# The membership of an edge compared once and copied to four heads by ScalarE, VectorE's pieces in another order, edges from unit 33

## The chip, the cores and the metric

One core of a Trainium2 chip runs the whole layer. The metric is the device time of one execution in microseconds; of several executions the median is given.

## What is computed

A graph layer on 1250 nodes of 512 numbers and 20000 edges, in three stages. The middle one is what the change touches: attention over the graph's edges (4 heads of 128) and dense attention over all nodes (8 heads of 64) are computed side by side and added to x. Cut to that:

```
xn = layernorm(x)
# graph attention over edges and one self-loop a node
h = (xn @ W).reshape(n, 4, 128)
alpha = leaky_relu(a_src[src] + a_dst[dst] + a_edge, 0.2)
amax = segment_max(alpha, dst)
ex = exp(alpha - amax[dst])
att = ex / (segment_sum(ex, dst)[dst] + 1e-16)
out = segment_sum(h[src] * att, dst) + bias      # then batch norm
# dense attention
q, k = relu(xn @ Wq.T + bq), relu(xn @ Wk.T + bk)
attn = softmax(q @ k.T / (k.sum(-1) + eps))
x = x + out + (attn @ v) @ Wo.T + bo
```

Before it the nodes are normalised and projected; after it comes a mixture of ten experts with convolutions.

## The kernel before, in words

**Edges.** The edges and self-loops are sorted by target into windows of 32 nodes (WD). GpSimd scatters one record an edge (its target's number in the window, its source, four logits) into a table in memory, 167 scatters (L760); SyncE reads the sorted table back as `rec_all` (L721). 128 edges are a chunk, 4 chunks (NB) a batch; there are 52 batches (NG). GpSimd gathers each batch's source rows into one of four buffers `feats` (L773).

**What one batch g goes through.** `spread_logits` on VectorE: `mine` (L853) is 1 where edge p belongs to target d, written for all four heads (128x512); `other` (L856) is its complement scaled to a very low number; `logit` (L858) adds the gathered logits; `wide` (L861) is logits spread over targets. TensorE transposes it (`turn_wide`, L1202). `join_max` (L867 to L881) reduces it to a maximum a target and makes running shifts, the products `pairs` (L877) and the factor of the accumulator. TensorE transposes `mine` (`turn_mine`, L1210), ScalarE copies that out of PSUM (`membership`, L1056), TensorE carries the shifts to the edges (`to_edges`, L1218). VectorE forms the exponents (`exponents`, L889 to L891), ScalarE the weights (`weights`, L1067), VectorE the weighted membership (`show_weights`, L897), TensorE the sums (`sum_messages`, L1228) and VectorE accumulates them (`accumulate`, L909). SyncE stores them.

**Dense attention** goes in units, also called ticks: 30 to a head (three spans of 512, 512 and 256 queries by ten tiles of keys), 240 in all. In unit t TensorE computes the scores of unit t + 1 (L1181, L1182), the product of the maxima of the next head (`maximum_logits`, L1157, into one bank, so it waits until VectorE has reduced the one before with `maximum`, L825 or L827), the edges' products that fall on the unit, and last the product with the values of unit t - 1 (L1194). ScalarE computes the exponentials (L1050). Twice a head VectorE makes a low part (L814, L817). Every tenth unit ScalarE copies the sums out (`copy_sums`, L1041) when TensorE has ended a span.

**What sets the order.** Nothing is scheduled by a program: each engine's instructions are written out unit by unit, and batch g starts at unit `TICK_OF[g]`, which spreads 52 batches evenly from unit `FIRST_TICK` to `LAST_TICK`. A piece of a batch stands a fixed number of units later: spreading 1, transposing 3, joining 4, membership's transpose 4 and its copy 5, edges' product and exponents 6, weights and weighted membership 7, sums 9, accumulation 10, store 11. Within a unit each engine has its pieces in the order written. Each engine works through its own list and waits on semaphores.

Of the kernel before, what the change touches and what calls it, by code (L numbers as in the profile page):

```python
# [64 lines left out]
def rows(t):  # L65
    return P if t < NT - 1 else LAST


def layer(nc, a, out):
# [19 lines left out]
    with ctx:  # L89
# [371 lines left out]
        FIRST_TICK, LAST_TICK = 28, 222  # L461
# [13 lines left out]
        AT_TARGET, AT_EXPO, AT_WEIGHT, AT_SHOW, AT_SUM, AT_ADD, AT_PUT = 6, 6, 7, 7, 9, 10, 11  # L475

# [3 lines left out]
        with ExitStack() as s:  # L480
# [54 lines left out]
            other = sb("other", [P, NB, WD])  # L535
            logit = [sb(f"logit{b}", [P, NB, GH]) for b in range(2)]
# [3 lines left out]
            a_dst_c = sb("a_dst_c", [P, NC])  # L540
            run_max = sb("run_max", [P, NC + 1])
            shifts = sb("shifts", [P, NC + 1])
# [62 lines left out]
            s_got = [sem(f"features_{b}_gathered") for b in range(NF)]  # L605
            s_wide = sem("wide_logits_ready")
# [32 lines left out]
            with nc.Block() as block:  # L639
# [145 lines left out]
                def _(dve):  # L785
# [64 lines left out]
                    def spread_logits(g):  # L850
                        chunks = slice(g * NB, (g + 1) * NB)
                        b = g % 2
                        step(dve.tensor_tensor(mine[b].rearrange("p c h d -> p c (h d)"),  # L853
                                               number_hd[:].rearrange("p h d -> p (h d)").unsqueeze(1).broadcast_to([P, NB, P]),
                                               rec_all[:, chunks, 0:1].broadcast_to([P, NB, P]), ALU.is_equal))
                        step(dve.tensor_scalar(other[:], mine[b][:, :, 0, :], 1.0, -LOW, ALU.subtract, ALU.mult))  # L856
# [6 lines left out]
                    def join_max(g):  # L863
# [12 lines left out]
                        for j, v in enumerate((a_dst_c[:, chunks], shifts[:, after])):  # L876
                            ins = dve.tensor_tensor(pairs[b][:, :, j, :], v.unsqueeze(2).broadcast_to([P, NB, GH]),  # L877
                                                    quarter[:].unsqueeze(1).broadcast_to([P, NB, GH]), ALU.mult)
                        ins.then_inc(s_pair, 1)
# [13 lines left out]
                    def show_weights(g):  # L893
                        dve.wait_ge(s_wt, g + 1)
                        if g:
                            dve.wait_ge(s_sum, g)
                        dve.tensor_tensor(shown, mine[g % 2], all_targets(weight[:]), ALU.mult).then_inc(s_shown, 1)  # L897
# [72 lines left out]
                    for i in range(len(QK)):  # L970
# [5 lines left out]
                        if i == 1:  # L976
                            dve.wait_ge(s_ct, 1)
                            dve.tensor_copy(a_dst_c[:], mine_ps[:, 0:NC]).then_inc(s_ctc, 1)
# [7 lines left out]
                    for tick in range(TICKS):  # L986
                        h, u = tick // NU, tick % NU
                        for g in batches(tick, AT_EXPO):
                            exponents(g)
# [1074 lines left out]
```

## Time and profile before

| | |
|---|---|
| median of 3 runs | 1442.22 us (1440.45 to 1445.54) |
| the profiled execution, its own time | 1450.81 us |
| its span | 1449.1 us |
| mean granted TensorE clock | 0.9 |
| TensorE busy | 1231.8 us (85%) |
| VectorE busy | 798.5 us (55%) |
| ScalarE busy | 356.1 us (25%) |
| GpSimd busy | 496.2 us (34%) |

The loop of units runs from 281 to 910 us of the span. Busy time is what the profiler's records cover; the granted clock is a share of full speed. A row of the timeline has start, duration, engine, line, operation, result and operands, and in brackets how long the engine was idle before it and what ended that. A wait's releaser is inferred from semaphores.

### The profile page before, as it was taken

What the parts mean: (1) busy time and instruction counts of PE and PEld (TensorE: products, weight loads), DVE (VectorE), ACT (ScalarE), POOL (GpSimd) and SP (SyncE); (2) the same over time, 40 slices, a digit from 0 to 9 for tenths busy, and PEclk for the clock granted to TensorE, in tenths of its full rate; (3) what the DMA queues carried; (4) which work ended last, traced back from release to release, by engine and by line L of the source; (5) the groups of instructions that cost most, each with busy time, mean ns of one, the idle gap of its engine ahead of it and who ended that gap; (6) DMA issues with size and microseconds to landing.
All of it is one profiled execution on the core that took longest, in us unless ns stands there. A gap on an engine that the chain in (4) does not pass through costs nothing. (4 is left out here: it accounts for less than half of the span.)

```text
span 1449.1 us, 18393 instructions
## 1 busy us (share of the span) xinstructions
PE 1231.8 (85%) x6426; PEld 777.0 (54%) x6426; DVE 798.5 (55%) x1922; ACT 356.1 (25%) x757; POOL 496.2 (34%) x522
## 2 busy tenths in 40 slices
PE   2937898896999999999999999575999999999960
PEld 1513343343565565656556566222788778766640
DVE  6995456343676878678776876158400231133325
ACT  0100211132324333333423233331211020133330
POOL 2006777776234343433334341201300007411132
PEclk9967999798789999889989989796999999999985
DMA  9401322425356565656645565503111038289858
GB/s 356 167 30 37 92 75 68 102 42 159 99 150 164 138 170 147 162 144 166 160 115 131 153 122 94 187 19 88 31 44 44 23 23 284 40 272 321 290 157 190
DMA packets 128868, 190.36 MB, mean 131 GB/s; under 512 B 41948, under 2 KB 85644, under 8 KB 124760
## 3 DMA queue, kind: packets, MB, share of 16 engines
q1 hardware_dynamic: 98584, 115.24, 27.2%
q0 software_dynamic: 30192, 73.95, 20.3%
q8 instruction: 52, 0.85, 0.2%
q14 instruction: 40, 0.33, 0.1%
HBM read 148.13 MB, written 48.58 MB: 136 GB/s over the span
## 5 line engine op out<-in xcount | busy, mean ns | idle before, releaser
L1194 PE MATMUL summed<-prob,v_now 128*128 128x512 f32 (+1 forms) x480 | 244.2, 594 | 0.1
L760 POOL DMA_INDIRECT rec_table<-rec,row_i x167 | 167.9, 1006 | 160.4 <-issue 160.4
L1050 ACT ACTIVATE prob<-logits_mn 128x512 f32<-128x512 f32 (+1 forms) x240 | 125.1, 526 | 210.6 <-PE logits_mn L1182 209.0
L1181 PE MATMUL logits_mn<-q_twice,k_both 128*128 128x512 f32 (+1 forms) x240 | 176.4, 735 | 0.4 <-ACT prob L1050 0.4
L773 POOL DMA_INDIRECT xn_t<-feature_table,row_i x104 | 104.0, 1000 | 170.8 <-PE acc_ps L1228 146.2
L773 POOL DMA_INDIRECT feat_c<-feature_table,row_i x104 | 102.1, 982 | 157.2 <-PE acc_ps L1228 132.8
L825 DVE TENSOR_REDUCE part_max<-logits_nm 128x1 f32<-128x512 f32 x150 | 102.8, 685 | 66.6 <-PE logits_nm L1157 66.4
L1610 PE MATMUL up<-yn_t_hi,w_hi 128*128 128x512 f32 (+1 forms) x360 | 129.1, 359 | 0.0
L1610 PE MATMUL up<-yn_t_lo,w_hi 128*128 128x512 f32 (+1 forms) x360 | 128.3, 356 | 0.0
L1610 PE MATMUL up<-yn_t_hi,w_lo 128*128 128x512 f32 (+1 forms) x360 | 128.0, 356 | 0.0
L1157 PE MATMUL logits_nm<-k_both,q_twice 64*128 64x512 f32 (+1 forms) x226 | 98.2, 462 | 24.7 <-DVE part_max L825 21.3
L1264 PE MATMUL logits_mn<-xn_t,att_rc 128*128 128x512 f32 (+1 forms) x192 | 80.9, 579 | 43.5 <-PEq L452 30.1
L1182 PE MATMUL logits_mn<-q_max,k_one 65*128 65x512 f32 (+1 forms) x240 | 91.4, 381 | 0.0
L1194 PEld LDWEIGHTS summed<-prob,v_now 128*128 128x128 f32 x480 | 79.7, 207 | 20.5 <-issue 17.8
L1157 PEld LDWEIGHTS logits_nm<-k_both,q_twice 64*128 64x128 f32 x226 | 41.3, 196 | 90.5 <-issue 44.2
L1843 DVE TENSOR_TENSOR w_lo<-w_f,w_hi 128x1536 fp32r<-128x1536 f32 x10 | 17.6, 1756 | 127.1 <-ACT w_hi L1777 127.1
L1264 PEld LDWEIGHTS logits_mn<-xn_t,att_rc 128*128 128x128 f32 x192 | 39.5, 209 | 83.1 <-issue 65.1
L1576 POOL DMA_INDIRECT token_table<-yn,x_slot_i x20 | 21.6, 1080 | 169.4 <-DVE x_slot_i L1955 163.6
L909 DVE SCALAR_TENSOR_TENSOR rec<-rec,acc_scale,acc_ps 128x129 f32<-128x129 f32 x208 | 72.2, 347 | 8.8 <-PE acc_ps L1228 3.1
L1181 PEld LDWEIGHTS logits_mn<-q_twice,k_both 128*128 128x128 f32 x240 | 49.6, 207 | 50.9 <-issue 40.4
L1610 PEld LDWEIGHTS up<-yn_t_hi,w_lo 128*128 128x128 f32 x360 | 68.8, 191 | 10.9
L1610 PEld LDWEIGHTS up<-yn_t_hi,w_hi 128*128 128x128 f32 x360 | 68.8, 191 | 10.5
(346 smaller groups left out, 2063.4 us busy)
## 6 DMA issues: line engine op xcount, KB each, us to landing
w_x<-in_experts SPq DMA_DIRECT2D x21, 1025.0 KB, 8.0
acc_table<-rec SPq DMA_DIRECT2D x208, 64.5 KB, 3.1
w_keep<-in_experts SPq DMA_DIRECT2D x8, 1025.0 KB, 7.0
tok<-token_table SPq DMA_DIRECT2D x29, 256.0 KB, 7.6
q_two<-q_table SPq DMA_DIRECT2D x16, 320.0 KB, 6.8
token_table<-in_x SPq DMA_DIRECT2D x2, 2500.0 KB, 18.4
k_two<-k_table SPq DMA_DIRECT2D x16, 312.5 KB, 6.2
x<-in_x SPq DMA_DIRECT2D x6, 768.0 KB, 6.5
```

What stands on the lines that cost most here:

```text
L760: pool.indirect_dma_start(rec_table, bass.IndirectOffsetOnAxis(ap=row_i[:, c:c + 1], axis=0), rec[:, c, :], None, bounds_check=P * NC - 1, ...
L773: pool.indirect_dma_start(feats[g % NF][:, i, :], None, feature_table, bass.IndirectOffsetOnAxis(ap=src_i[:, c:c + 1], axis=0)).then_inc(s ...
L825: dve.tensor_reduce(part_max[:, t, j:j + 1], bank[:, 0:n], AX.X, ALU.max, negate=True).then_inc(s_max, 1)
L909: dve.scalar_tensor_tensor(out=acc[g % 2][:, i, :], in0=before, scalar=scale[:, c:c + 1], in1=acc_view(i), op0=ALU.mult, op1=ALU.add).then ...
L1050: act.activation(prob[0:rows(m), k % 3, 0:n], logits_mn[k % 2][0:rows(m), 0:n], ACT.Exp).then_inc(s_pr, 1)
L1157: ins = pe.matmul(bank[:, r * n:(r + 1) * n], q_twice[b][0:MD, (t + r) * P:(t + r + 1) * P], k_both[b][0:MD, at:at + n], start=True, stop= ...
L1181: pe.matmul(logits_mn[k % 2][0:rows(m), 0:n], k_both[b][:, cols], q_twice[b][:, at:at + n], start=True, stop=False)
L1182: pe.matmul(logits_mn[k % 2][0:rows(m), 0:n], k_one[b][:, cols], q_max[b][:, at:at + n], start=False, stop=True).then_inc(s_mn, 1)
L1194: pe.matmul(summed[:, 0:n], v_now[h % NS][0:rows(m), m, :], prob[0:rows(m), k % 3, 0:n], start=(m == 0), stop=(m == NT - 1)).then_inc(s_pv, 1)
L1264: ins = pe.matmul(logits_mn[bank][:, 0:n], w[:, k, m * P:(m + 1) * P], xn_t[:, k, at:at + n], start=(k == 0), stop=(k == KT - 1))
L1576: pool.indirect_dma_start(token_table, bass.IndirectOffsetOnAxis(ap=slot_i[:, r, t:t + 1], axis=0), yn[:, t, :], None, bounds_check=SLOTS - 1,
L1610: ins = pe.matmul(bank, w, x, start=start and n == 0, stop=stop and n == len(passes) - 1)
```

## The change

Four edits and the lines that they need:

1. `FIRST_TICK` goes from 28 to 33: the 52 batches are spread over 189 units instead of 194.
2. `mine` is no longer made by VectorE. It compares once into `near` (128 edges, 4 chunks, 32 targets), and ScalarE copies that out to the four heads two units into the batch (`copy_to_heads`). `turn_mine` and `show_weights` wait for the copy.
3. `a_dst_c` and `shifts` lie in one tensor, so that `pairs` is one product instead of two.
4. VectorE's pieces in a unit were: exponents, maximum, low part, accumulation, weighted membership, joining, spreading. They are now: accumulation, joining, maximum, low part, exponents, weighted membership, spreading.

```diff
-        FIRST_TICK, LAST_TICK = 28, 222
+        FIRST_TICK, LAST_TICK = 33, 222
...
+        AT_HEADS = 2
...
-            a_dst_c = sb("a_dst_c", [P, NC])
+            both = sb("a_dst_and_shifts", [P, 2, NC + 1])
+            a_dst_c = both[:, 0, 1:NC + 1]
...
-            shifts = sb("shifts", [P, NC + 1])
+            shifts = both[:, 1, :]
...
                     def spread_logits(g):
                         chunks = slice(g * NB, (g + 1) * NB)
                         b = g % 2
-                        step(dve.tensor_tensor(mine[b].rearrange("p c h d -> p c (h d)"),
-                                               number_hd[:].rearrange("p h d -> p (h d)").unsqueeze(1).broadcast_to([P, NB, P]),
-                                               rec_all[:, chunks, 0:1].broadcast_to([P, NB, P]), ALU.is_equal))
-                        step(dve.tensor_scalar(other[:], mine[b][:, :, 0, :], 1.0, -LOW, ALU.subtract, ALU.mult))
+                        if g >= 2:
+                            dve.wait_ge(s_copied, g - 1)
+                        dve.tensor_tensor(near[b][:], number_hd[:, 0:1, :].broadcast_to([P, NB, WD]),
+                                          rec_all[:, chunks, 0:1].broadcast_to([P, NB, WD]), ALU.is_equal).then_inc(s_near, 1)
+                        dve.wait_ge(s_near, g + 1)
+                        step(dve.tensor_scalar(other[:], near[b][:], 1.0, -LOW, ALU.subtract, ALU.mult))
...
-                        for j, v in enumerate((a_dst_c[:, chunks], shifts[:, after])):
-                            ins = dve.tensor_tensor(pairs[b][:, :, j, :], v.unsqueeze(2).broadcast_to([P, NB, GH]),
-                                                    quarter[:].unsqueeze(1).broadcast_to([P, NB, GH]), ALU.mult)
-                        ins.then_inc(s_pair, 1)
+                        dve.tensor_tensor(pairs[b][:], both[:, :, after].rearrange("p j c -> p c j").unsqueeze(3).broadcast_to([P, NB, 2, GH]),
+                                          quarter[:].unsqueeze(1).unsqueeze(1).broadcast_to([P, NB, 2, GH]), ALU.mult).then_inc(s_pair, 1)
...
                     def show_weights(g):
...
+                        dve.wait_ge(s_copied, g + 1)
...
                     for tick in range(TICKS):
                         h, u = tick // NU, tick % NU
-                        for g in batches(tick, AT_EXPO):
-                            exponents(g)
+                        for g in batches(tick, AT_ADD):
+                            accumulate(g)
+                        for g in batches(tick, AT_JOIN):
+                            join_max(g)
                         if h + 1 < MH and 1 <= u <= NM:
                             maximum(h + 1, u - 1)
                         if 2 <= h + 2 < MH and u in (10, 14):
                             low_part(h + 2, u // 14)
-                        for g in batches(tick, AT_ADD):
-                            accumulate(g)
+                        for g in batches(tick, AT_EXPO):
+                            exponents(g)
                         for g in batches(tick, AT_SHOW):
                             show_weights(g)
-                        for g in batches(tick, AT_JOIN):
-                            join_max(g)
...
+                    def copy_to_heads(g):
+                        act.wait_ge(s_near, g + 1)
+                        if g >= 2:
+                            act.wait_ge(s_shown, g - 1)
+                            act.wait_ge(s_mine, g - 1)
+                        act.copy(mine[g % 2], near[g % 2][:].unsqueeze(2).broadcast_to([P, NB, GH, WD])).then_inc(s_copied, 1)
...
                         for g in batches(tick, AT_WEIGHT):
                             weights(g)
+                        for g in batches(tick, AT_HEADS):
+                            copy_to_heads(g)
...
                         if g:
                             pe.wait_ge(s_mt, g)
                             pe.wait_ge(s_ex, g)
+                        pe.wait_ge(s_copied, g + 1)
```

What VectorE does around two batches that are three units apart, of the kernel before (units 130 and 131; `q_max` is a low part, `x<-x,edge_weight` the weighted membership, `part_max` the maximum):

```order
L827 TENSOR_REDUCE part_max<-logits_nm 128x2
L814 TENSOR_TENSOR q_max<-q_two,q_twice 64x1280
L897 TENSOR_TENSOR x<-x,edge_weight 128x512
L867 TENSOR_REDUCE chunk_max<-wide_t 128x4
L869 SCALAR_TENSOR_TENSOR run_max<-reset,run_max,chunk_max 128x4
L871 TENSOR_TENSOR shifts<-run_max,a_dst_c 128x4
L872 SCALAR_TENSOR_TENSOR shifts<-shifts 128x4
L877 TENSOR_TENSOR pairs<-a_dst_c,quarter 128x4x4
L877 TENSOR_TENSOR pairs<-shifts,quarter 128x4x4
L880 TENSOR_TENSOR acc_scale<-shifts 128x4
L881 SCALAR_TENSOR_TENSOR acc_scale<-acc_scale,reset 128x4
L825 TENSOR_REDUCE part_max<-logits_nm 128x1
```

The weighted membership and the joining both stand between two maxima. The same meeting of pieces in the changed kernel (units 166 and 167):

```order
L875 TENSOR_REDUCE chunk_max<-wide_t 128x4
L877 SCALAR_TENSOR_TENSOR run_max<-reset,run_max,chunk_max 128x4
L879 TENSOR_TENSOR a_dst_and_shifts<-run_max,a_dst_and_shifts 128x4
L880 SCALAR_TENSOR_TENSOR a_dst_and_shifts<-a_dst_and_shifts 128x4
L884 TENSOR_TENSOR pairs<-a_dst_and_shifts,quarter 128x32
L886 TENSOR_TENSOR acc_scale<-a_dst_and_shifts 128x4
L887 SCALAR_TENSOR_TENSOR acc_scale<-acc_scale,reset 128x4
L831 TENSOR_REDUCE part_max<-logits_nm 128x1
L904 TENSOR_TENSOR x<-x,edge_weight 128x512
L831 TENSOR_REDUCE part_max<-logits_nm 128x1
L861 TENSOR_TENSOR near<-number_hd,rec_all 128x128
```

The joining now stands ahead of the unit's maximum and the weighted membership behind it.

ScalarE's list around unit 40, before (`x<-mine_ps` is the copy of the membership's transpose, `raw<-summed` that of the sums):

```order
L1050 ACTIVATE prob<-logits_mn 128x512
L1041 COPY raw<-summed 128x512
L1056 COPY x<-mine_ps 128x512
L1050 ACTIVATE prob<-logits_mn 128x512
L1061 ACTIVATE acc_scale<-acc_scale 128x4
L1050 ACTIVATE prob<-logits_mn 128x512
L1067 ACTIVATE edge_weight<-expo 128x16
```

The membership's copy stands behind the copy of sums. And in the changed kernel:

```order
L1048 COPY raw<-summed 128x512
L1081 ACTIVATE edge_weight<-expo 128x16
L1057 ACTIVATE prob<-logits_mn 128x512
L1070 COPY x<-mine_ps 128x512
L1057 ACTIVATE prob<-logits_mn 128x512
L1075 ACTIVATE acc_scale<-acc_scale 128x4
L1064 COPY x<-near 128x512
L1057 ACTIVATE prob<-logits_mn 128x512
```

The weights' exponential stands behind the copy of sums here, and the new copy to the heads is last in its unit, ahead of the next exponential.

## Rows read from the trace of the kernel before

**Rows 1.** Windows: length, busy PE PEld DVE ACT POOL (xcount), TensorE's clock, DMA, GB/s

```profile
338.00:355.00 17.00, 4.23 (x15) 2.83 (x14) 2.88 (x6) 1.82 (x4) 9.48 (x10) 0.64 0.82 234
355.00:860.00 505.00, 483.76 (x3230) 302.24 (x3229) 381.84 (x1112) 165.60 (x368) 187.51 (x190) 0.90 0.57 145
```

**Rows 2.** Timeline around the first batch: start us, us, engine, line, operation, [idle before]

```profile
312.07 0.80 PE L1181 MATMUL logits_mn<-q_twice,k_both 128*128 128x512 f32 x1
...
314.02 0.79 PE L1181 MATMUL logits_mn<-q_twice,k_both 128*128 128x512 f32 x1
...
338.64 0.36 SPq L721 DMA_DIRECT2D rec_all<-rec_table  x1
...
338.84 0.58 PE L1181 MATMUL logits_mn<-q_twice,k_both 128*128 128x512 f32 x1
...
351.83 0.18 DVE L858 TENSOR_TENSOR logit<-xn_t,rec_all 128x16 f32<-128x16 f32 x1 [7.46 <-DMA xn_t<-feature_table,row_i]
...
352.88 1.09 PE L1202 MATMUL wide_t<-ident,x 128*128 128x128 f32 x4 [12.28 <-DVE x L861]
```

**Rows 3.** TensorE's waits from 355 to 860: us in total, times, longest us

```profile
PE logits_nm L1157 <- DVE part_max L825: 15.7, 20, 2.0
```

**Rows 4.** Timeline of units 129 to 139, and the window behind the wait

```profile
637.96 0.58 ACT L1041 COPY raw<-summed 128x512 f32<-128x512 f32 x1 [4.71 <-PE summed L1194]
...
638.44 0.22 ACT L1067 ACTIVATE edge_weight<-expo 128x16 f32<-128x16 f32 x1
...
639.07 0.68 DVE L897 TENSOR_TENSOR x<-x,edge_weight 128x512 f32<-128x512 f32 x1
...
639.67 0.68 DVE L867 TENSOR_REDUCE chunk_max<-wide_t 128x4 f32<-128x512 f32 x1
...
641.50 0.68 DVE L825 TENSOR_REDUCE part_max<-logits_nm 128x1 f32<-128x512 f32 x1
...
642.23 0.49 PE L1157 MATMUL logits_nm<-k_both,q_twice 64*128 64x512 f32 x1 [1.96 <-DVE part_max L825]
...
644.00:647.00 3.00, 3.00 (x36) 1.98 (x35) 2.20 (x6) 0.22 (x1) 0.78 (x1) 0.50 0.03 5
...
646.93 1.42 PE L1181 MATMUL logits_mn<-q_twice,k_both 128*128 128x512 f32 x1
...
651.26 1.42 PE L1181 MATMUL logits_mn<-q_twice,k_both 128*128 128x512 f32 x1
...
654.61 0.80 PE L1181 MATMUL logits_mn<-q_twice,k_both 128*128 128x512 f32 x1
657.56 0.80 PE L1181 MATMUL logits_mn<-q_twice,k_both 128*128 128x512 f32 x1
660.40 0.80 PE L1181 MATMUL logits_mn<-q_twice,k_both 128*128 128x512 f32 x1
662.78 0.80 PE L1181 MATMUL logits_mn<-q_twice,k_both 128*98 128x512 f32 x1
```

**Rows 5.** Timeline where ScalarE's copy of the membership is late

```profile
384.23 0.58 ACT L1041 COPY raw<-summed 128x512 f32<-128x512 f32 x1 [4.49 <-PE summed L1194]
...
385.36 1.06 PE L1218 MATMUL mine_ps<-pairs,x 128*128 128x8 f32 x8 [0.60 <-ACT x L1056]
```

**Rows 6.** Groups by line and form: count, busy us, mean ns, idle before

```profile
L909 DVE SCALAR_TENSOR_TENSOR rec<-rec,acc_scale,acc_ps 128x129 f32<-128x129 f32 x208 | 72.2, 347 | 8.8 <-PE acc_ps L1228 3.1
L861 DVE TENSOR_TENSOR x<-other,logit 128x512 f32<-128x512 f32 x52 | 36.1, 694 | 1.8
L853 DVE TENSOR_TENSOR x<-number_hd,rec_all 128x512 f32<-128x512 f32 x52 | 35.5, 682 | 0.1
L1056 ACT COPY x<-mine_ps 128x512 f32<-128x512 f32 x52 | 30.5, 586 | 16.6 <-PE mine_ps L1210 16.5
L856 DVE TENSOR_SCALAR other<-x 128x128 f32<-128x128 f32 x52 | 11.8, 228 | 1.8
L877 DVE TENSOR_TENSOR pairs<-shifts,quarter 128x16 f32<-128x16 f32 x52 | 8.8, 169 | 0.2
```

More of the change, by code:

```diff
@@ L535, in layer @@
             other = sb("other", [P, NB, WD])
+            near = [sb(f"near{b}", [P, NB, WD]) for b in range(2)]
             logit = [sb(f"logit{b}", [P, NB, GH]) for b in range(2)]
@@ L605, in layer @@
             s_got = [sem(f"features_{b}_gathered") for b in range(NF)]
+            s_near = sem("membership_ready")
+            s_copied = sem("membership_copied_to_heads")
             s_wide = sem("wide_logits_ready")
@@ L977, in _ @@
                             dve.wait_ge(s_ct, 1)
-                            dve.tensor_copy(a_dst_c[:], mine_ps[:, 0:NC]).then_inc(s_ctc, 1)
+                            dve.tensor_copy(a_dst_c, mine_ps[:, 0:NC]).then_inc(s_ctc, 1)
                             dve.tensor_copy(reset[:], mine_ps[:, NC:2 * NC]).then_inc(s_ctc, 1)
```

## The prediction

> **What bounds the kernel now.** I read the windows view first. Between 355 and 860 us, the part of the fused loop in which attention and the graph's edges run together, TensorE is busy for 483.76 of 505.00 us, VectorE for 381.84 and ScalarE for 165.60 [rows 1]. So TensorE bounds this stretch, and two things are left to win there: the 21.2 us in which it is idle, and its clock, granted at 0.90 on the mean. The clock has two levels, 1.0 and 0.5 (2.4 and 1.2 GHz), so a mean of 0.90 is 2 x 0.10 x 505 = 101 us at the lower one. The stretch before it, 338 to 355, is nearly empty: 4.23 us of TensorE in 17 [rows 1].
>
> The timeline shows what that hole is [rows 2]. TensorE waits 12.28 us for VectorE's first wide logits (L861), and VectorE waits 7.46 us for the first gathered features. These depend on the records, which SyncE can only read back at 338.64, when GpSimd's scatter has ended. Units of attention without edge work take 1.95 us (312.07 to 314.02) [rows 2].
>
> Next, where the idle time inside the loop comes from. The waits view names one pair above all: the maxima's product (L1157) waits 20 times, 15.7 us in all, for VectorE to have read the bank before (L825) [rows 3]. The timeline of one such place shows how: after a low part, VectorE does the weighted membership (639.07) and the joining of maxima (639.67) one behind the other, and only at 641.50 the maximum that TensorE waits for; it goes on at 642.23 after 1.96 us [rows 4]. Worse is what follows: the granted clock is 0.50 in 644 to 647, and a unit with one edge transposition takes 4.33 us (646.93 to 651.26) where the like of it takes 2.38 (660.40 to 662.78) [rows 4]. Half clock thus loses 1 - 2.38 / 4.33 = 45% of its time: 101 x 0.45 = 46 us. With the idle 21 us, 67 us of this stretch can be won at the most. The spell here lasts some 10 us, so 101 us are about ten of them.
>
> This happens where two batches are three units apart instead of four. With 52 batches from unit 28 to 222, ten of the 51 steps are threes. A second, smaller cause is ScalarE's order: the copy of sums (384.23) waits for a unit's last product, the membership's copy stands behind it, and the product to the edges waits 0.60 us (385.36) [rows 5].
>
> **The change, part by part.**
>
> Edges from unit 33. Nothing that the first batch waits for depends on the unit: the read-back stands five units later in SyncE's program, with no transfer between the two places, and it waited for the scatter until 338.64 anyway. The load of the output weights moves behind unit 31's transfers of sums and values; its only reader is the mixing after the loop. So the features come at 351.83 and the wide logits are ready at about 352.7, as before. TensorE meanwhile has five more units to do: it starts unit 36 at 338.84 + 5 x 1.95 = 348.6 instead of standing [rows 2]. Its next maxima's product, about 0.9 us into the unit (estimate: the score products are a little under half of the 1.95), waits for the maximum that VectorE has behind the first batch, so until 352.7 + 0.7 = 353.4. The hole shrinks from 12.8 (12.28 and the 0.5 us ahead of it) to 3.9 us: **-8.9 us**. The clock falls there as before; I take that as equal. The end is unchanged, since the last batch stays at unit 222.
>
> VectorE's work. The 128x512 comparison (682 ns) becomes a 128x128 one; two of 128x16 (169 ns) become one of 128x32 [rows 6]. From 169 ns at 16 elements and 682 at 512 the slope is 1.03 ns, so 285 ns for 128 elements and 186 for 32. Per batch 0.40 us and for the pair about 0.1 (an estimate below 2 x 169 - 186 = 152 ns, since two in a row overlap) are saved; 52 x 0.5 = 26 us of VectorE. By the nearest row in size, the tensor-by-scalar subtraction of 128 elements (228 ns) [rows 6], it would be 0.45 for the first and 29 us in all. The Trainium skill (VectorE: DVE Perf Modes, Mode 2×_2P) says that fp32 tensor_scalar can run at two results a cycle and fp32 tensor_tensor only at one; by it the 285 is right and the 228 is not. None of the 26 us lies on TensorE's path by itself; it counts where VectorE is late.
>
> ScalarE's work. 52 copies of 128x512: the nearest row is its copy of the membership's transpose, 586 ns from PSUM [rows 6]; from SBUF I take 0.6 us, 31 us in all, bounded by 228 ns below and the 694 ns of VectorE's 128x512 above. The Trainium skill (VectorE: DVE Perf Modes, The TRN2 errata) gives ScalarE 224 cycles and one per element from SBUF at 1.2 GHz, an estimate of 613 ns; by it the sum stays. ScalarE is a third busy, and an exponential has to be ready only a unit after its scores, so I cost the copies at nothing while that cover is there. What is queued behind a copy is the next exponential, and behind it TensorE's next-but-one scores: the first rival below.
>
> VectorE's order. The accumulation and the joining, whose inputs TensorE made in the unit before, now stand ahead of the unit's maximum; exponents, weighted membership and spreading stand behind it. VectorE's pieces are spreading 682 + 228 + 171 + 694 = 1.77 us before and 1.4 after, joining 1.83 (639.67 to 641.50) and 1.73, exponents 0.6, weighted membership 0.69, accumulation 4 x 347 = 1.39, maximum 0.68 a unit [rows 4, 6]. Three units that hold each piece once are 8.3 us before and 7.9 after. TensorE's own time for three units is 3 x 1.95 and the batch's products: 2 x 0.43 (2.38 - 1.95) for two transpositions, 0.9 for the edges' and 1.0 for the messages' (2.84 and 2.95 us against 1.95, 657.56 and 654.61) [rows 2, 4], 8.6 in all. So VectorE had 0.3 us of room at a step of three, less than one wait for the edges' product or one low part takes, and has 0.7 now; and the maximum no longer stands behind exponents that wait for TensorE's product of the same unit, nor behind the weighted membership and the joining together. Steps of three rise from ten to fifteen (189 / 51 = 3.7), but by this none of them should stop TensorE alone.
>
> What is late next. (a) The weights' exponential stands behind the copy of sums when a batch's seventh unit is a multiple of ten: in the trace the sums end and the weights come at 638.44 [rows 4]. The weighted membership then starts 1.4 us into the next unit, and now the joining and the maximum stand behind it: 1.4 + 0.7 + 1.7 + 0.7 = 4.5 us against about 2.8 allowed in the short units. That is new, at units 81, 111 and, milder, 181. (b) The membership behind the copy of sums [rows 5] stays at units 131 and 161. (c) In the short units (256 columns) four units give TensorE an estimated 7.9 us (four times 1.3, two thirds of 1.95, and 2.8 for the batch) and VectorE 5.8 + 4 x 0.65 = 8.4, so there it stays a little late. I count two spells for (a), two for (b), one for (c) and one unforeseen: six of the ten stay. Half clock goes from 101 to 60 us, its loss from 46 to 27; idle time from 21 to 13. **-27 us**.
>
> Sum: 8.9 + 27 = 36 us less than the profiled execution's 1450.8, so 1415. That execution was 8.6 us over the median of the runs shown; against 1442.2 the forecast is **1406 us**.
>
> **The rivals.**
>
> *The copies stop TensorE (slower).* ScalarE takes its instructions in order, and each copy first waits for VectorE's comparison, which stands at the end of its unit. If it comes over about 2 us late into the next unit, the exponential behind it misses TensorE's scores. Price: 0.6 us a batch, 31 us, less the 8.9 of the start: 1442 + 31 - 9 = 1464. For it: a wait of 0.60 us on ScalarE is seen to reach TensorE [rows 5]. Against: a unit with a copy gives ScalarE 0.6 + 0.2 + 0.6 = 1.4 of 2.4 us. Chance 0.10.
>
> *Fifteen close steps cost as much as ten did.* The shorter pitch eats what the order and the 26 us give, and only the start is won: 1442 - 9 = 1433. For it: ten threes went with about ten spells, and half again as many would lose 30 us more. Against: the balance of 7.9 to 8.6 above. Chance 0.18.
>
> *The order removes nearly all.* If (a) and (b) are absorbed too, one or two spells stay and a third of the idle time: 8.9 + 46 x 0.85 + 14 = 61, so 1382. Against: row 385.36, a cause that the change doesn't touch [rows 5]. Chance 0.17.
>
> *The start doesn't gain.* If the records come later still, or the five units are lost again behind the first batch, and the spells stay, nothing measurable changes. Chance 0.05.
>
> **How the numbers follow.** The forecast has 0.50: 1406. The range goes from the rival without spells, 1382, to the one that wins only the start, 1434, and leaves out the slower one and what lies beyond 1382. A measurement of this kernel tells 0.3% (4 us) from no change. Faster 0.50 + 0.18 + 0.17 = 0.85; same 0.05; slower 0.10.
>
> **What would show it.** TensorE's wait for the first wide logits or the maximum ahead of it near 4 us; the waits for L825's line well under 15.7 us; granted clock over the loop near 0.94; VectorE's busy time 26 us less and ScalarE's 31 more; the close steps (units 36, 47, 58, ...) without a spell, units 81 and 111 with one. Wrong, if the loop's clock is still 0.90, or if scores wait for exponentials behind the new copies.

## The result and the profile after

| | before | after |
|---|---|---|
| median of 4 runs each, us | 1443.88 (1440.45 to 1467.83) | 1401.22 (1392.97 to 1407.22) |
| ratio of after to before | | 0.9708, 95% interval 0.9637 to 0.9779 |
| the profiled execution, us (its span) | 1450.8 (1449.1) | 1404.42 (1402.3) |
| mean granted clock of the whole execution | 0.90 | 0.923 |

The kernel is 2.9% faster, and 1401.22 us lies 5 us below the forecast of 1406. The ratios and their intervals, here and below, leave out the executions that took over 1.5% longer than the fastest of the same kernel; the medians and ranges count every execution.

The page of after, its first part: busy time of each engine, its share of the span, instructions.

```profile
PE 1198.3 (85%) x6426; PEld 757.8 (54%) x6426; DVE 777.0 (55%) x1870; ACT 380.8 (27%) x809; POOL 495.5 (35%) x522
```

VectorE has 21.5 us less work than before (798.5), ScalarE 24.7 us more (356.1). The windows of after, in the columns of [rows 1]: the stretch around the first batch, the loop from 355 to 860, two stretches behind one wait and two around another like it.

```profile
336.00:353.00 17.00, 11.83 (x36) 5.65 (x34) 5.22 (x10) 7.73 (x13) 8.28 (x10) 0.95 0.72 214
355.00:860.00 505.00, 491.34 (x3597) 312.37 (x3595) 387.24 (x1156) 205.40 (x460) 196.49 (x200) 0.97 0.63 156
...
474.00:476.00 2.00, 1.07 (x9) 0.62 (x13) 1.08 (x5) 0.20 (x1) 0.00 (x0) 0.59 0.87 214
...
478.00:488.00 10.00, 10.00 (x33) 7.72 (x33) 6.21 (x20) 1.37 (x4) 3.69 (x4) 0.50 0.50 133
554.00:558.00 4.00, 1.99 (x25) 1.50 (x28) 3.64 (x13) 1.77 (x6) 0.00 (x0) 1.00 0.99 325
558.00:562.00 4.00, 4.00 (x49) 3.25 (x37) 3.56 (x11) 0.75 (x3) 2.39 (x3) 1.00 0.37 101
```

Against the same 505 us of before [rows 1], TensorE is idle for 13.7 us instead of 21.2, and its mean clock is 0.97 instead of 0.90: 2 x 0.03 x 505 = 30 us at the lower level instead of 101. The loop now ends at 859, so this window holds all of what is left of it; in the 48 us of before's loop that lie beyond the window TensorE was never idle and the clock stood at 1.00, so there was nothing to win there.

TensorE's waits of after in that stretch, in the columns of [rows 3].

```profile
PE logits_nm L1173 <- DVE part_max L831: 8.9, 9, 2.0
...
PE logits_nm L1173 <- DVE part_max L833: 1.0, 2, 0.6
PE mine_ps L1235 <- ACT x L1070: 0.9, 2, 0.6
```

L1173 and L831 are the lines of [rows 3] with their new numbers. Before had no wait of the second kind (L833) there. So the waits for the maxima fall from 20 times and 15.7 us to 11 times and 9.9 us, though the close steps have risen from ten to fifteen.

The timeline of after around the first batch and in unit 82, as in [rows 2] and [rows 4].

```profile
338.53 0.36 SPq L727 DMA_DIRECT2D rec_all<-rec_table  x1
...
347.28 0.80 PE L1197 MATMUL logits_mn<-q_twice,k_both 128*128 128x512 f32 x1
...
351.49 0.20 DVE L866 TENSOR_TENSOR logit<-xn_t,rec_all 128x16 f32<-128x16 f32 x1 [4.74 <-DMA xn_t<-feature_table,row_i]
...
353.01 0.79 PE L1173 MATMUL logits_nm<-k_both,q_twice 64*128 64x512 f32 x1 [4.69 <-DVE part_max L833]
...
471.10 0.58 ACT L1048 COPY raw<-summed 128x512 f32<-128x512 f32 x1 [5.11 <-PE summed L1210]
471.58 0.22 ACT L1081 ACTIVATE edge_weight<-expo 128x16 f32<-128x16 f32 x1
...
471.83 0.69 DVE L904 TENSOR_TENSOR x<-x,edge_weight 128x512 f32<-128x512 f32 x1 [1.61 <-ACT edge_weight L1081]
...
472.44 0.68 DVE L875 TENSOR_REDUCE chunk_max<-wide_t 128x4 f32<-128x512 f32 x1
...
474.19 0.68 DVE L831 TENSOR_REDUCE part_max<-logits_nm 128x1 f32<-128x512 f32 x1
...
474.93 0.79 PE L1173 MATMUL logits_nm<-k_both,q_twice 64*128 64x512 f32 x1 [2.00 <-DVE part_max L831]
```

The records come back at 338.53, as before (338.64), and TensorE, which stood for 12.28 us then, now has units 31 to 35 to do and stands for 4.69. In unit 82 ScalarE's copy of sums holds the weights' exponential back until 471.58; VectorE stands 1.61 us for it, and the weighted membership (L904), the joining of maxima and then the maximum (L831) follow, so TensorE waits 2.00 us. This is case (a) of the prediction. The same wait comes in unit 112 (2.01 us, until 557.19), but the windows above show the clock at 0.50 behind the first and at 1.00 behind the second.

The groups of after that answer to [rows 6].

```profile
L1064 ACT COPY x<-near 128x512 f32<-128x512 f32 x52 | 32.2, 619 | 33.8 <-DVE near L861 33.7
L861 DVE TENSOR_TENSOR near<-number_hd,rec_all 128x128 f32<-128x128 f32 x52 | 14.7, 283 | 0.2
L864 DVE TENSOR_SCALAR other<-near 128x128 f32<-128x128 f32 x52 | 11.9, 228 | 1.8
```

**Where the time went.** The loop, from its first score product to its last, takes 579.6 us (279.32 to 858.88) instead of 627.6 (280.93 to 908.54), 48.0 us less; the two profiled executions differ by 46.4, so the loop has it all, and what stands ahead of it and behind it does not gain. Its parts: the hole at the first batch 7.6 us (12.28 to 4.69), idle time 7.5 (21.2 to 13.7), and the clock (101 - 30) x 0.45 = 32. They add up to 47. The last is an estimate: it takes the 45% of the prediction for every microsecond at the lower level.

### The profile page after: what moved, and what is told of

The parts are those of the page before. It is cut to its first block and busy times, and to the rows that moved or that the text cites. A ratio compares the mean times of both kernels' runs of the same rounds, so it can differ in the third digit from the quotient of the medians.

```text
span 1402.3 us, 18444 instructions
## 1 busy us (share of the span) xinstructions
PE 1198.3 (85%) x6426; PEld 757.8 (54%) x6426; DVE 777.0 (55%) x1870; ACT 380.8 (27%) x809; POOL 495.5 (35%) x522
## 5 line engine op out<-in xcount | busy, mean ns | idle before, releaser
L1210 PE MATMUL summed<-prob,v_now 128*128 128x512 f32 (+1 forms) x480 | 231.2, 565 | 0.3 <-ACT raw L1048 0.2
L1197 PE MATMUL logits_mn<-q_twice,k_both 128*128 128x512 f32 (+1 forms) x240 | 167.5, 698 | 0.4 <-ACT prob L1057 0.4
L831 DVE TENSOR_REDUCE part_max<-logits_nm 128x1 f32<-128x512 f32 x150 | 102.9, 686 | 81.4 <-PE logits_nm L1173 81.2
L1173 PE MATMUL logits_nm<-k_both,q_twice 64*128 64x512 f32 (+1 forms) x226 | 95.4, 449 | 23.4 <-DVE part_max L831 14.6
L1198 PE MATMUL logits_mn<-q_max,k_one 65*128 65x512 f32 (+1 forms) x240 | 88.4, 368 | 0.0
L1210 PEld LDWEIGHTS summed<-prob,v_now 128*128 128x128 f32 x480 | 75.0, 196 | 21.6 <-issue 18.8
L1173 PEld LDWEIGHTS logits_nm<-k_both,q_twice 64*128 64x128 f32 x226 | 40.0, 190 | 85.6 <-issue 49.3
L1627 PEld LDWEIGHTS up<-yn_t_lo,w_hi 128*128 128x128 f32 x360 | 69.0, 192 | 10.4
```

The source lines that it names most:

```text
L831: dve.tensor_reduce(part_max[:, t, j:j + 1], bank[:, 0:n], AX.X, ALU.max, negate=True).then_inc(s_max, 1)
L1173: ins = pe.matmul(bank[:, r * n:(r + 1) * n], q_twice[b][0:MD, (t + r) * P:(t + r + 1) * P], k_both[b][0:MD, at:at + n], start=True, stop= ...
L1197: pe.matmul(logits_mn[k % 2][0:rows(m), 0:n], k_both[b][:, cols], q_twice[b][:, at:at + n], start=True, stop=False)
L1198: pe.matmul(logits_mn[k % 2][0:rows(m), 0:n], k_one[b][:, cols], q_max[b][:, at:at + n], start=False, stop=True).then_inc(s_mn, 1)
L1210: pe.matmul(summed[:, 0:n], v_now[h % NS][0:rows(m), m, :], prob[0:rows(m), k % 3, 0:n], start=(m == 0), stop=(m == NT - 1)).then_inc(s_pv, 1)
L1627: ins = pe.matmul(bank, w, x, start=start and n == 0, stop=stop and n == len(passes) - 1)
```

## The experiments

My theory: VectorE's order is the main cause, by taking the maximum out from behind work that comes late; the start and the copy add a little. The rivals: the start alone, the smaller comparison alone, and that the copies on ScalarE cost something that the rest hides. Each kernel was executed 6 to 12 times, and one execution was profiled. Runs of one group share a chip and its runs of before, whose medians were 1443.74 us (e1 to e4), 1450.24 (e5 to e8) and 1445.00 (e9 to e12). Because these differ, the ratios are compared, not the medians.

**e1, the start alone.** Before, with one number changed.

```diff
-        FIRST_TICK, LAST_TICK = 28, 222
+        FIRST_TICK, LAST_TICK = 33, 222
```

> The kernel before with the edges from unit 33 and nothing else. My theory: the hole before the first wide logits falls from 12.8 us to 4 to 5 us, but VectorE's old order now meets fifteen close steps instead of ten, each with its wait at the maxima's product and some with a spell at half clock, so the gain of 8 to 9 us is mostly eaten: 1435 to 1455 us. Rival (close steps cost nothing in themselves, the clock falls by chance): the whole of the start is kept, 1430 to 1434 us.

Measured: 1444.38 us, ratio 1.0002 (0.9978 to 1.0026). TensorE's waits of e1 from 355 to 860:

```profile
PE logits_nm L1157 <- DVE part_max L825: 15.7, 23, 2.3
PE logits_nm L1157 <- DVE part_max L827: 3.0, 3, 2.0
```

The hole at the first batch does shrink, to 3.77 us, but the maxima are waited for 26 times and 18.7 us where before had 20 times and 15.7 us [rows 3], and the clock of the stretch is 0.89. So with the old order the later start brings nothing; that much is measured. Why is clear only in part: the hole is 8.5 us shorter, and TensorE's idle time behind it rises from 21.2 to 23.9 us, which gives back 2.7. The clock does not settle the rest. This execution has 36 us at 0.53 straight behind the first batch (350 to 386), but e6 and e8 have a like stretch with the new order and e4 half as much with the old, and the mean clock of all twelve executions, 0.904, is that of before, 0.903.

**e2, the order alone.** Before with VectorE's pieces in the new order. The spreading then needs a wait of its own on the weighted membership two batches back, which the old order gave.

```diff
+                        if g >= 2:
+                            dve.wait_ge(s_shown, g - 1)
...
-                        for g in batches(tick, AT_EXPO):
-                            exponents(g)
+                        for g in batches(tick, AT_ADD):
+                            accumulate(g)
+                        for g in batches(tick, AT_JOIN):
+                            join_max(g)
                         if h + 1 < MH and 1 <= u <= NM:
                             maximum(h + 1, u - 1)
...
-                        for g in batches(tick, AT_ADD):
-                            accumulate(g)
+                        for g in batches(tick, AT_EXPO):
+                            exponents(g)
                         for g in batches(tick, AT_SHOW):
                             show_weights(g)
-                        for g in batches(tick, AT_JOIN):
-                            join_max(g)
```

> The kernel before with VectorE's pieces in the new order (and one wait of VectorE on its own weighted membership, which the new order needs), edges from unit 28, comparison for all heads on VectorE. My theory: the order is what frees the maxima from the close steps: the wait for line 825 falls from 15.7 us to under 8, half clock in the loop from 101 us to about 60, the time to 1412 to 1425 us. Rival (the lighter VectorE is what counts): 1435 to 1442 us, and the spells stay where they were.

Measured: 1416.43 us, ratio 0.9838 (0.9793 to 0.9883). The order alone gives 1.6%, more than half of the change's 2.9%. But it does not do so in the way that I expected. TensorE's waits of e2 from 355 to 860, and its window:

```profile
PE logits_nm L1159 <- DVE part_max L825: 13.5, 16, 2.1
...
PE logits_nm L1159 <- DVE part_max L827: 1.9, 2, 1.1
```

```profile
355.00:860.00 505.00, 485.68 (x3545) 306.15 (x3543) 409.36 (x1200) 178.23 (x405) 190.65 (x198) 0.98 0.61 154
```

The waits for the maxima hardly fall, to 15.4 us in 18 times against 15.7 in 20 (I had expected under 8 us), while the clock rises from 0.90 to 0.98: some 20 us at the lower level and not 60. That is no peculiarity of the profiled execution. The mean clock of the six executions is 0.920 against 0.903 of the 29 of before, which makes about 228 and 279 us at the lower level; at 45% the 51 us between them are worth 23 us (an estimate), of the 27 us by which the mean times differ. So what the order alone gives comes mostly through the clock and hardly through shorter waits.

**e3, the copy and the smaller comparison alone.** After with the old order and edges from unit 28 (the two diffs above, the other way round).

> The changed kernel with the old order of VectorE's pieces and edges from unit 28: only the comparison made once, ScalarE's copy and the one product. My theory: 26 us less work on VectorE, but the maximum still stands behind the exponents, so about half of the spells stay: 1425 to 1438 us. Rival (the lighter VectorE is what counts): 1405 to 1418 us. Rival (the copies stop TensorE): over 1445 us.

Measured: 1438.78 us, ratio 0.9960 (0.9932 to 0.9987), at the upper end of what I expected. TensorE waits for the maxima as often as in before:

```profile
PE logits_nm L1173 <- DVE part_max L831: 15.4, 21, 1.9
```

Taking VectorE's 0.5 us a batch away does not remove those waits; what it gives is 0.4%.

**e4, the change with the old order.** After with the order of before, edges from 33.

> The changed kernel with the old order of VectorE's pieces, edges still from unit 33. My theory: the start is kept, the close steps stop TensorE again in part: 1415 to 1432 us. Rival (the lighter VectorE is what counts, the order does nothing): 1398 to 1405 us, as the changed kernel.

Measured: 1433.57 us, ratio 0.9931 (0.9896 to 0.9966), a little above what I expected. The wait for L831 is 16.0 us in 21 times. Against after, the order is worth 2.2% here and in e2 1.6%: the closer the batches stand, the more the order seems to give, though the intervals overlap.

**e5, the change with edges from unit 28.**

```diff
-        FIRST_TICK, LAST_TICK = 33, 222
+        FIRST_TICK, LAST_TICK = 28, 222
```

> The changed kernel with the edges from unit 28 again. My theory: the hole at the start is back at about 12 to 13 us and everything else stays, or gets a little better, as there are ten close steps instead of fifteen: 1406 to 1413 us. Rival (the later start brings nothing, since the five units are lost again): 1398 to 1403 us.

Measured: 1412.50 us, ratio 0.9782 (0.9741 to 0.9824). So with the new order and the copy, the start is worth 0.7%, some 10 us, which fits the prediction's 8.9; the intervals of e5 and after overlap a little. With neither (e1) it was worth nothing. The profiled execution of e5 took 1429.17 us, 17 over its median, and its windows show one reason:

```profile
296.00:346.00 50.00, 50.00 (x74) 20.83 (x74) 12.38 (x16) 10.98 (x17) 30.22 (x31) 0.50 0.15 31
```

TensorE is busy all of these 50 us, and the granted clock stays at 0.50. It came to the first batch so late that it had no hole there at all, so the hole of 12 to 13 us that I expected back can't be read in this execution.

**e6, VectorE makes the whole membership.** Before with the new order and edges from 33: after without the copy and without the joined pairs.

> The new order and unit 33, but VectorE makes the membership for all heads as before, two products for the pairs, no copy by ScalarE (and one wait of VectorE on its own weighted membership). My theory: 26 us more on VectorE leave it only 0.3 us of room in a close step, so some spells come back: 1405 to 1418 us. Rival (order and start are all): 1398 to 1403 us.

Measured: 1411.76 us, ratio 0.9764 (0.9706 to 0.9822). TensorE waits for the maxima 18 times, 13.1 us, where after has 11 times and 9.9 us. After (0.9708, and 0.9697 in e12) is lower by 0.6%; the intervals overlap, so the copy's share in the full change is a tendency, which agrees with the 0.4% of e3.

**e7, the copy of sums behind the edges' work.** After, with one piece of ScalarE's loop moved. It bears on cases (a) and (b), where the weights and the membership stand behind that copy.

```diff
                             exponentials(tick)
-                        if tick % NT == 0 and 0 < tick <= MH * NU:
-                            copy_sums(tick // NT - 1)
...
                         for g in batches(tick, AT_WEIGHT):
                             weights(g)
+                        if tick % NT == 0 and 0 < tick <= MH * NU:
+                            copy_sums(tick // NT - 1)
                         for g in batches(tick, AT_HEADS):
                             copy_to_heads(g)
```

> The changed kernel with ScalarE's copy of the sums moved behind the membership's copy and the weights of its unit, ahead of the copy to the heads. My theory: the two waits of 2.0 us of the maxima's product in units 82 and 112 and the waits of 0.60 and 0.32 us of the edges' product in units 131 and 161 go, and with them two or three spells at half clock: 1385 to 1395 us. Rival (the spells come by chance, or the late copy holds up the next span's first product): no change, 1396 to 1406 us.

Measured: 1387.60 us, ratio 0.9620 (0.9572 to 0.9668), so 0.9% below after (the intervals of the two just touch). TensorE's waits from 355 to 860, the windows of e7, and the timeline of unit 82:

```profile
PE logits_nm L1173 <- DVE part_max L831: 4.6, 9, 1.0
PE logits_nm L1173 <- DVE part_max L833: 1.0, 2, 0.6
```

```profile
355.00:835.00 480.00, 473.74 (x3531) 300.74 (x3529) 384.50 (x1149) 202.03 (x450) 193.66 (x199) 0.99 0.65 163
```

```profile
466.14 0.22 ACT L1081 ACTIVATE edge_weight<-expo 128x16 f32<-128x16 f32 x1 [1.50 <-DVE expo L897]
...
469.74 0.58 ACT L1048 COPY raw<-summed 128x512 f32<-128x512 f32 x1 [3.39 <-PE summed L1210]
...
471.94 0.50 PE L1173 MATMUL logits_nm<-k_both,q_twice 64*128 64x512 f32 x1 [0.36 <-DVE part_max L831]
```

The weights no longer wait for the sums' last product: they come 3.6 us before the copy of sums, where in after they came behind it. The wait of 2.00 us becomes 0.36, the membership's copy is waited for no more, and no wait in the loop behind the first batch is over 1.0 us. All three spells that after has behind the first batch go with their waits: the wait of 0.44 us in unit 142, too, came from weights that stood behind a copy of sums (L1048 at 634.88, L1081 at 635.37), and e7 has none there.

**e8, every membership copied twice.** After, with a second copy of the same size behind each, into a buffer that nobody reads; that copy is extra work that the reference doesn't ask for. VectorE's next comparison and SyncE's late load wait for it too (not shown).

```diff
...
                         act.copy(mine[g % 2], near[g % 2][:].unsqueeze(2).broadcast_to([P, NB, GH, WD])).then_inc(s_copied, 1)
+                        if g:
+                            act.wait_ge(s_spare, g)
+                        act.copy(spare_copy, near[g % 2][:].unsqueeze(2).broadcast_to([P, NB, GH, WD])).then_inc(s_spare, 1)
...
```

> The changed kernel with every copy to the heads made a second time by ScalarE, into a place that nobody reads: 52 x 0.6 = 32 us more of ScalarE's work, behind the first copy. My theory: ScalarE's copy is hidden behind TensorE, so at most 5 us more: 1398 to 1408 us. Rival (the copy reaches TensorE through the exponentials): 20 us or more, over 1420 us.

Measured: 1411.85 us, ratio 0.9686 (0.9623 to 0.9749). The median is 4 us above what I expected, but before too was slower in this group, and the ratio is that of after, with an interval of 0.6% (9 us) to each side. The second copy's group and the one wait of TensorE behind ScalarE's exponentials that the run shows from 355 to 860:

```profile
L1071 ACT COPY x<-near 128x512 f32<-128x512 f32 x52 | 32.1, 618 | 0.0
```

```profile
PE logits_mn L1204 <- ACT prob L1061: 0.4, 1, 0.4
```

32 us more of ScalarE's work make TensorE wait 0.4 us. TensorE's waits in units 82 and 112 (2.00 and 2.01 us) are as in after. So the first 32 are hidden as well, and the rival by which the copies stop TensorE, at 31 us, falls.

**e9, the exponents ahead of the maximum.** After, with one piece of the new order put back.

```diff
                         for g in batches(tick, AT_JOIN):
                             join_max(g)
+                        for g in batches(tick, AT_EXPO):
+                            exponents(g)
                         if h + 1 < MH and 1 <= u <= NM:
                             maximum(h + 1, u - 1)
...
-                        for g in batches(tick, AT_EXPO):
-                            exponents(g)
```

> The changed kernel with one piece of VectorE's order moved back: the exponents again stand ahead of the unit's maximum, while the accumulation and the joining stay in front of both. My theory: what keeps the maxima on time is that the maximum doesn't stand behind a wait for TensorE's product of the same unit; with the exponents ahead of it VectorE starts each close step late, waits for line 831 rise from 8.9 to over 15 us, and the time is 1415 to 1435 us, near that of the whole old order (1434). Rival (it is the accumulation and the joining that matter): 1398 to 1408 us.

Measured: 1418.27 us, ratio 0.9781 (0.9734 to 0.9828). The wait for L831 is 11.4 us in 14 times, less than the 15 I expected; the two neighbours have 16.0 in 21 (e4) and 8.0 in 8 (e12). The ratio too lies between theirs, 0.9931 and 0.9697. So it is not the exponents alone: about a third of the order's worth comes from them (0.8 of 2.3%), the rest, by subtraction, from moving the joining and the accumulation ahead of the maximum. The intervals are 0.5% to each side, so the third is rough.

**e10, e7 with edges from unit 35.**

```diff
-        FIRST_TICK, LAST_TICK = 33, 222
+        FIRST_TICK, LAST_TICK = 35, 222
```

> The version with the sums copied later (1387.6 us) and the edges from unit 35 in place of 33. My theory: the wait of 6.2 us ahead of the first batch falls by the 3.9 us of two units to about 2, and the closer pitch (187 units, seventeen close steps) costs 0 to 2 us: 1382 to 1387 us. Rival (close steps still cost 1 us or more each): 1388 us or more.

Measured: 1379.39 us, ratio 0.9556 (0.9507 to 0.9605), the fastest of all and 3 us below what I expected. Its wait for the first batch, and its windows:

```profile
352.95 0.49 PE L1173 MATMUL logits_nm<-k_both,q_twice 64*128 64x512 f32 x1 [1.35 <-DVE part_max L831]
```

```profile
355.00:830.00 475.00, 467.86 (x3529) 298.11 (x3531) 384.13 (x1149) 201.04 (x448) 195.63 (x199) 1.00 0.65 165
```

The hole is 1.35 us, and behind it, up to 830, the clock is at the higher level but for 3 us. TensorE is idle for 7.1 of 475 us.

**e11, before with the later copy of sums.** The same move as in e7, made in before.

> The kernel before with only ScalarE's copy of the sums moved behind the membership's copy and the weights. My theory: this removes the two waits of 0.55 and 0.60 us of the edges' product and the spells behind them (21 us at half clock, 9 us of time), and makes some weights earlier, which shortens the worst close step: 1425 to 1436 us. Rival (it counts only where the weighted membership stands ahead of the joining, as in the new order): 1440 to 1446 us.

Measured: 1433.10 us, ratio 0.9912 (0.9873 to 0.9951). The move is worth 0.9% in both kernels, so it is a cause of its own, and not only where the new order is: the change leaves that copy where it was. The maxima are still waited for 19 times, 15.0 us.

**e12, the change once more**, unaltered.

> The changed kernel once more, as the measure for the other three in this group: 1398 to 1405 us, with three or four spells at half clock, one of them behind the wait of 2.0 us in unit 82.

Measured: 1401.35 us, ratio 0.9697 (0.9639 to 0.9755), like the first time. The window of its profiled execution:

```profile
355.00:860.00 505.00, 491.54 (x3593) 312.70 (x3592) 386.39 (x1153) 205.01 (x459) 195.12 (x198) 0.97 0.62 155
```

The waits are those of after almost to the hundredth: 2.00 us in unit 82, 2.01 in unit 112, 0.60 at unit 131. But here the clock falls behind the second (0.50 from 552 to 554) and stays at 1.00 behind the first, the other way round than in after. I had expected the spell behind the first, and three or four in all; there were six short ones.

**All together.** The three parts form a full table of ratios to before:

| | old order | new order |
|---|---|---|
| nothing else | 1 | 0.9838 (e2) |
| start at 33 | 1.0002 (e1) | 0.9764 (e6) |
| copy, smaller comparison, pairs | 0.9960 (e3) | 0.9782 (e5) |
| both | 0.9931 (e4) | 0.9708, 0.9697 (after, e12) |

And TensorE's waits for the maxima in the profiled executions, from 355 to 860, us and times (both lines of `maximum`):

| | old order | new order |
|---|---|---|
| nothing else | 15.7, 20 | 15.4, 18 |
| start at 33 | 18.7, 26 | 13.1, 18 |
| copy, smaller comparison, pairs | 15.9, 22 | 12.6, 15 |
| both | 17.5, 22 | 9.9, 11 (e12: 9.0, 10) |

Read across, the order gives 1.6 to 2.4%; read down, the start gives nothing to 0.3% with the old order and 0.7 to 0.8% with the new one, and the copy's part 0.4 to 0.7% everywhere. An interval is 0.2 to 0.7% to each side, so the order's part is sure, the start's with the new order likely, and the others near the limit of what these runs tell. The second table doesn't run beside the first: the order gives its 1.6% in the first row without shortening the waits, and only together with the start or the copy does it shorten them, by 3 to 8 us.

## Why the prediction was right, and where it was off

**The hole at the first batch** was foreseen at 3.9 us and measured 4.69; in e12 it was 6.52. The read-back stayed at 338.5, and TensorE had its five more units, as argued. Its arrival at the wait moves with its clock in the units ahead (unit 31 starts at 337.25 here and at 338.84 before [rows 2]), so the hole is not a fixed number: it is 2.3 to 6.5 us in the eight profiled executions with edges from 33. As a term that stands by itself, though, the -8.9 us was wrong: e1 shows that without the order it is worth nothing. The sum came out because the order was part of the change.

**VectorE's and ScalarE's work.** The small comparison takes 283 ns, foreseen 285. The Trainium skill (VectorE: DVE Perf Modes, Mode 2×_2P) has fp32 tensor_tensor at one result a cycle only; the trace agrees, with 283 ns against 228 for the tensor-by-scalar form of the same size. The copy takes 619 ns against the 600 taken, 32.2 us in all. VectorE's whole falls by 21.5 us and not 26, ScalarE's rises by 24.7 and not 32; the differences lie in other rows of the two executions, and I did not settle them. Neither matters much: e8 shows that ScalarE's work is hidden twice over, and e3 that the lighter VectorE is worth 0.4% with its order as it was.

**The order.** The prediction's balance said that close steps would no longer stop TensorE by themselves. The waits for L825's line fell from 15.7 to 8.9 us [rows 3]. That the order is the main cause of the shorter time, e2, e4 and e9 show. The prediction's path from the one to the other was this: the order takes the maximum out from behind late work, so TensorE waits less, so the clock falls less often. It holds only in part. With the order alone (e2) the waits stayed at 15.4 us, and yet the lower level fell from 101 us to some 20. The waits shrank where the start or the copy came with it (e6, e5, after). Which property of the new order spares the clock, when the waits are as long as before, these runs leave open.

**What is late next.** Case (a) came where the prediction had it, by the chain it named (L1081, L904, L875, L831): the maxima of units 81 and 111 were late, and TensorE waited for them in units 82 and 112, 2.0 us each. At 181 it was milder, as foreseen, 0.89 us in unit 182. A milder form of it, without the joining, came at unit 141, which the prediction doesn't list: 0.44 us in unit 142. Of case (b), the 0.60 us came at unit 131 with a spell of half clock, at 161 only 0.32 us and no spell. e7 confirms the cause of both by taking these waits away or, in 82 and 112, down to 0.36 and 0.32 us. Case (c), the short units, left other waits up to 0.9 us, with no spell behind them.

**The size of the second term** is where it was off: -27 foreseen, of which 19 by the clock and 8 of idle time. The profiled executions give 32 by the clock and 7.5 of idle time. Three spells were seen behind the first batch (at 474, 606 and 638), not six, since only one of the two waits of (a), one of the two of (b) and the unlisted wait in unit 142 had one. The prediction gave each such wait a spell, at a fixed price, and that is not how it went. The idle time itself was foreseen rightly (13, measured 13.7). Part of the 32 is chance: the execution of before lay 7 us above its median, that of after 3. An estimate from the medians is 42.7 in all, less 15 of hole and idle time, 28 by the clock. Two slips in the prediction's sums change nothing: TensorE's four short units are 4 x 1.3 + 2.8 = 8.0 us and not 7.9, and 8.9 + 46 x 0.85 + 14 is 62 and not 61, which puts the lower bound at 1380.

**The rivals.** That the copies stop TensorE is refuted by e8. That the shorter pitch eats the gain is true with the old order, where it left nothing of the start either (e1), and false with the new one. That nearly all spells go is not what the change does, but it is what e7 and e10 do: 9.6 us (6.2 of them straight behind the first batch) and 3.4 us at the lower clock, and 1387.6 and 1379.4 us.

## What to carry to other kernels

On an engine that works in order beside the bound one, put the pieces whose inputs come from the unit before ahead of the one that the bound engine waits for, and those that wait for the same unit behind it; here this was worth four times as much as taking work off that engine (1.6% against 0.4%). Then look for the same fault on the next engine: a copy of sums, needed by nobody soon, stood ahead of what was needed at once, and moving it gave another 0.9%. The later start paid next to nothing without the new order and 0.7% with it: measure such edits together as well as alone. And check by what path a gain comes: the order alone shortened the time by 1.6%, and the waits that it was made for by 0.3 us.

## What the runs showed of the hardware

The same wait did not always have the same price. In after, 2.00 us of TensorE's waiting in unit 82 was followed by the clock at 0.50 until 488, and 2.01 us in unit 112 by none; in e12, with the same waits, it was the other way round. Short waits had a spell behind them too: 0.60 us at 606 in after, then 0.50 from 608 to 614. And e2 had five waits of over 1 us for the maxima and three spells behind the first batch, where before had seven such waits and twelve spells. And in e5 the clock stood at 0.50 for all of 296 to 346 with TensorE busy for 50.00 of 50 us, where after has 1.00 in the same part of the program (and 135 products in 40 us, against e5's 74 in 50):

```profile
296.00:336.00 40.00, 39.89 (x135) 20.81 (x136) 16.52 (x23) 14.99 (x29) 30.86 (x31) 1.00 0.20 41
```

Such differences are what spreads the runs of one kernel: the mean clock of every execution was recorded, and it goes with the time. Of the 29 executions of before beside e1 to e4 the shortest took 1438.12 us at a clock of 0.911 and the longest 1465.64 at 0.882; over all 29 the correlation of time and clock is -0.95. What sets off a spell in one execution and not in the next is not shown, as only one execution of each kernel was profiled. For the same reason the half-clock time of one execution is no measure of an edit: e3's was 65 us and before's 100 at nearly the same waits, while their medians differ by 5 us. The mean clock of all executions of a kernel, as beside e2, is the better measure.
